# Expert blocks in two passes over the batches, with the first half's token sums made during the second pass

## The chip, the cores and the metric

The kernel runs on one core of a Trainium2 chip, in float32. The metric is the device time of one execution in microseconds (us). The engines are TensorE (PE in the rows; PEld is its weight load), VectorE (DVE), ScalarE (ACT), GpSimd (POOL) and SyncE (SP), which here only issues transfers. Sixteen DMA engines move the data.

## The reference, cut to what matters

16 batches of 512 tokens with 256 features each are normalised, go through 16-head causal attention, and beside it through a mixture of 32 experts: each token chooses 4 of them.

```python
topk_scores, topk_idx = jax.lax.top_k(scores, TOPK)                  # TOPK = 4, E = 32
topk_scores = topk_scores / jnp.clip(topk_scores.sum(axis=-1, keepdims=True), 1e-12, None)
h = jax.nn.silu(jnp.einsum('nd,ehd->neh', flat, gate_w)) * jnp.einsum('nd,ehd->neh', flat, up_w)
expert_out = jnp.einsum('neh,edh->ned', h, down_w)
sel = jnp.take_along_axis(expert_out, topk_idx[:, :, None], axis=1)
out = (sel * topk_scores.astype(flat.dtype)[:, :, None]).sum(axis=1)
out = out + jax.nn.silu(flat @ sgate_w.T) * (flat @ sup_w.T) @ sdown_w.T
...
x = x + attention(xn) + ffn(xn)
```

The output has 8192 rows (tokens) of 256 values: the input, plus attention, plus the shared expert, plus four weighted rows of chosen experts.

## The kernel before, in words

There are three stages one after the other, and each starts when every engine has left the one before it.

**Phase A** (`phase_a`) loops over the 16 batches: layer norm, attention, the shared expert, the routing. For each batch it stores input + attention + shared expert to `sum_dram` (8192 x 256). It also copies each token's normalised row, with its weight and its number token*4+j, to the regions of its four experts in the DRAM tensor `values`, by indirect transfers of GpSimd. A region is filled in the order of the batches. `counts` (an [128, 32] tile) holds how many rows each expert has so far; the steps `exps`/`rank_a`/`rank_b` of VectorE read and raise it once for each batch (L818, L840). The order of these steps between the attention steps is written out by hand in `ORDER`; TensorE, VectorE and ScalarE each take it in this order.

**Phase BC** (`phase_bc`) first works out a plan: the number of 128-row blocks of each expert (`nb_f`, L1364 to L1367), a transpose and a running sum with small matmuls, and then, for each of NBLOCK = 288 block numbers, the block's `place` in `values` and its `expert` (L1378 to L1395, a chain of operations on one row of 288 values, where each waits for the one before). 288 is the most blocks there can be (8192*4/128 + 32); block numbers beyond the real ones point to a blank block whose rows' numbers are out of bounds, so that nothing is stored for them. All 32 experts' weights lie in SBUF.

Then the 288 blocks run in a pipeline over five engines. For block n:
- SP loads it to `xg[n % 16]` (L1195), 129 KB, in groups of four blocks (`stage`), each after block n - 16 has left the same buffer's partner `yb` (a wait for `y_out`).
- TensorE transposes it (`xT`, L1293), VectorE copies the transpose to `x_t` (`front`, L1402), TensorE makes gate and up (`gu`, L1304), ScalarE the tanh (L1213), VectorE the three operations of `stage` (L1409, L1410 and L1415, which writes `hw`), TensorE the transpose of `hw` (`hT`, L1312), ScalarE its copy, TensorE the down product (`y`, L1318), ScalarE its copy to `yb` (L1227).
- GpSimd scatters the 128 rows to row token*4+j of `y_dram` (L1266, indirect).

TensorE's order is xT(n+1), gu(n), hT(n-1), y(n-2). VectorE's is front(n+1), stage(n), front(n+2), stage(n+1) and so on. Both have two buffers for each intermediate. The blocks are written as 16 ahead of a loop, LOOPS = 8 turns of a loop over BODY = 32 blocks, and 16 behind it. Once in each turn SP also loads an eighth of `sum_dram` (1 MB) to the tile `sums` (L1200).

**Phase D** (`phase_d`) goes over 64 tiles of 128 tokens: SP loads the tile's 512 rows of `y_dram` (512 KB, L1459), VectorE adds them up in three operations (L1478, L1480, and L1484 with `sums`), ScalarE's queue stores 128 KB of output (L1467). Four tiles are in flight.

Of the kernel before, what the change touches and what calls it, by code (L numbers as in the profile page):

```python
# [34 lines left out]
P = 128  # L35
# [23 lines left out]
NBLOCK = TOKENS * TOPK // P + E  # L59
BLANK = E * RB + 3 * TOPK  # L60
# [117 lines left out]
def block_kernel(nc, x, wqkvr, wo, wgu_s, wd_s, bias, wgu_e, wd_e, rope_cos, rope_sin, out):  # L178
# [5 lines left out]
    with ctx:  # L184
# [9 lines left out]
        counts = sb("counts", [P, E])  # L194
# [7 lines left out]
        phase_a(nc, sb, sem, ident, iota_e, counts, we_gu, we_d, ps_g, ps_u, ps_av, x, wqkvr, wgu_e, wd_e, wo, wgu_s, wd_s, bias,  # L202
                rope_cos, rope_sin, values, sum_dram)
        phase_bcd(nc, sb, sem, ident, iota_e, counts, we_gu, we_d, ps_g, ps_u, ps_av, values, sum_dram, y_dram, out)


def phase_a(nc, sb_, sem, ident, iota_e, counts, we_gu, we_d, ps_g, ps_u, ps_av, x, wqkvr, wgu_e, wd_e, wo, wgu_s, wd_s, bias,
            rope_cos, rope_sin, values, sum_dram):
    stack = ExitStack()
    with stack:  # L210
# [99 lines left out]
        dest_f = sb("dest_f", [P, NT * TOPK])  # L310

# [144 lines left out]
        def _(pool):  # L456
# [25 lines left out]
            const(pool.memset(counts[:], 0.0))  # L482
# [180 lines left out]
        def _(dve):  # L663
            front = Chain(dve, dve_front, 2 + 3 + 3 * 3 + 6 + 7, passed_dve)
# [127 lines left out]
            def route(b, step, env):  # L792
# [25 lines left out]
                front.link(b, nc.vector.tensor_tensor(base[:], counts[:], region[:], ALU.add))  # L818

# [13 lines left out]
            def rank_b(b, step, env):  # L833
# [6 lines left out]
                nc.vector.tensor_tensor(counts[:], counts[:], ps_g[bank][:, NT * E:(NT + 1) * E], ALU.add  # L840
# [269 lines left out]
def phase_bcd(nc, sb_, sem, ident, iota_e, counts, we_gu, we_d, ps_g, ps_u, ps_av, values, sum_dram, y_dram, out):  # L1110
    outer = ExitStack()
    with outer:

        sums = sb_("sums_in", [P, TOKENS // P, D], F32, outer)
        phase_bc(nc, sb_, sem, ident, iota_e, counts, we_gu, we_d, ps_g, ps_u, ps_av, values, sum_dram, y_dram, sums)
        phase_d(nc, sb_, sem, y_dram, sums, out)


def phase_bc(nc, sb_, sem, ident, iota_e, counts, we_gu, we_d, ps_g, ps_u, ps_av, values, sum_dram, y_dram, sums):
    stack = ExitStack()  # L1120
    with stack:
        def sb(name, shape, dt=F32):
# [4 lines left out]
        nb_i = sb("nb_i", [P, E], I32)  # L1127
        nb_f = sb("nb_f", [P, E])
        nb_c = sb("nb_c", [E, 3])
        tri = sb("tri", [E, E])  # L1130
        one_c = sb("one_c", [E, 1])
        yb_all = sb("yb_all", [P, 16, D])
        plan_rows = yb_all[:, :, :].rearrange("p k n -> p (k n)")
        blk_i, past = plan_rows[0:E, 0:NBLOCK], plan_rows[0:E, NBLOCK:2 * NBLOCK]
        row_f = plan_rows[0:1, 2 * NBLOCK:5 * NBLOCK].rearrange("p (r n) -> p r n", r=3)
# [24 lines left out]
                                                      ("xt_sb", "tanh_sb", "gate_sb", "h_sb", "ht_sb", "y_sb")]  # L1160
        block = stack.enter_context(nc.Block())
        BODY = 2 * NR
        LOOPS = (NBLOCK - 2 * NR) // BODY
        assert NBLOCK == 2 * NR + LOOPS * BODY

        def expert_loop(eng, stage, once=None):

            for n in range(NR):
                stage(n, n, True)
            with eng.Fori(0, LOOPS) as i:  # L1170
                for k in range(BODY):
                    stage(i * BODY + NR + k, k % NR, False)
                    if once and k == NR:
                        once(i)
            for n in range(NBLOCK - NR, NBLOCK):
                stage(n, n % NR, False)
# [4 lines left out]
        def _(sp):  # L1181
# [71 lines left out]
        def _(pool):  # L1253
            pool.iota(blk_i[:], pattern=[[1, NBLOCK]], base=0, channel_multiplier=0,
                      allow_small_or_imprecise_dtypes=True).then_inc(c_pool, 1)
            pool.memset(one_c[:], 1.0).then_inc(c_pool, 1)
            pool.memset(tri[:], 0.0).then_inc(c_pool, 1)
            pool.wait_ge(c_pool, 3)

            pool.affine_select(out=tri[:], in_=tri[:], compare_op=ALU.is_ge, fill=1.0, base=-1,  # L1260
                               pattern=[[-1, E]], channel_multiplier=1).then_inc(c_pool, 1)
# [266 lines left out]
```

## Time and profile before

| | |
|---|---|
| median of 3 runs | 1935.46 us (1932.69 to 1936.52) |
| the profiled execution's own time | 1937.33 us |
| its span (first to last instruction) | 1935.5 us |
| phase A, to its last transfer issue | 0 to 1286 us |
| plan | 1291.5 to 1302.7 us |
| blocks, first transpose to last scatter | 1306.5 to 1801.7 us |
| phase D, from its first transfer issue | 1811.2 to 1935.5 us |

The profile is one execution; all positions are in us from the start of its span. Busy digits are tenths of each of 40 equal slices of 48.4 us. In the rows, "A <- B" behind an idle time says what ended that idle time; "issue" is time in which the engine waited for nothing that the profile shows. The idle time that matters is only that of the engine which sets the pace of a stage.

### The profile page before, as it was taken

To read this page: it belongs to the slowest core of one execution; us is meant where nothing else is said; L and a number is where in the kernel's file an instruction comes from. 1 tells how busy PE (TensorE), PEld (TensorE's weight loads), DVE (VectorE), ACT (ScalarE), POOL (GpSimd) and SP (SyncE) were. 2 spreads that over 40 slices of the span, in tenths; PEclk is the share of its full clock that TensorE was granted. 3 is DMA by queue.
4 is the path that set the end of the run, shared out by engine and by line. 5 is a ranking of instruction groups with operands and counts; after the bars stand their busy time and mean duration, and the time that the engine had idled before them with its cause. 6 is when DMAs were issued, how large, how long until landed. Compare 5 with 4: busy or idle time off the path is not lost. (4 is left out here: it accounts for less than half of the span.)

```text
span 1935.5 us, 43303 instructions
## 1 busy us (share of the span) xinstructions
PE 1694.9 (88%) x11825; PEld 1053.8 (54%) x11826; DVE 1361.4 (70%) x3462; ACT 792.4 (41%) x1667; POOL 709.0 (37%) x714
## 2 busy tenths in 40 slices
PE   5999999999999999999999999659999999999100
PEld 2455455554554554555545545337888888888100
DVE  5977877878778778788787786425666666666487
ACT  2544445345345444453453453314445444444000
POOL 4432423323324334233242242104556555555100
PEclk8999999999999999999999998679999999999655
DMA  7273372561652734725617536765555555554599
GB/s 140 74 129 62 97 120 49 116 103 49 122 72 82 125 59 100 120 46 116 95 55 126 69 85 109 204 184 163 170 172 176 170 172 168 166 170 124 190 350 328
DMA packets 171118, 253.08 MB, mean 131 GB/s; under 512 B 24758, under 2 KB 120895, under 8 KB 171073
## 3 DMA queue, kind: packets, MB, share of 16 engines
q1 hardware_dynamic: 123136, 164.14, 40.9%
q0 software_dynamic: 26112, 67.42, 9.8%
q10 hardware_dynamic: 21824, 20.98, 3.5%
q8 instruction: 21, 0.34, 0.1%
q14 instruction: 25, 0.20, 0.0%
HBM read 112.54 MB, written 92.70 MB: 106 GB/s over the span
## 5 line engine op out<-in xcount | busy, mean ns | idle before, releaser
L746 DVE TENSOR_REDUCE neg<-ps_u 128x2 f32<-128x768 f32 (+3 forms) x384 | 389.7, 1042 | 66.6 <-PE ps_u L999 61.7
L531 POOL DMA_INDIRECT values<-we_gu,slot x256 | 249.7, 975 | 397.3 <-ACT we_gu L603 229.3
L1266 POOL DMA_INDIRECT y_dram<-yb_all,xg x288 | 282.9, 982 | 226.4 <-issue 188.0
L977 PE MATMUL ps_g<-we_gu 128*128 128x512 f32 x512 | 253.8, 625 | 0.0
L623 ACT ACTIVATE probs<-ps_u 128x1024 f32<-128x1024 f32 x160 | 160.1, 1023 | 166.2 <-PE ps_u L1040 166.2
L993 PE MATMUL ps_u<-k_st,q_st 48*128 48x128 f32 (+3 forms) x1024 | 178.4, 394 | 42.9 <-ACT we_d L623 26.2
L623 ACT ACTIVATE we_d<-ps_u 128x1024 f32<-128x1024 f32 x160 | 159.5, 1020 | 105.5 <-PE ps_u L1040 95.8
L521 POOL TENSOR_TENSOR we_gu<-we_d,we_gu 128x512 fp32r<-128x512 f32 x64 | 81.7, 1287 | 289.1 <-ACT we_gu L571 289.1
L993 PEld LDWEIGHTS ps_u<-k_st,q_st 48*128 48x128 f32 x1024 | 88.6, 190 | 159.4 <-DVE neg L746 76.9
L1318 PE MATMUL ps_u<-we_d,h_t 128*128 x576 | 173.7, 383 | 0.0
L1026 PE MATMUL ps_u<-q_st,k_st 50*128 50x512 f32 (+3 forms) x1024 | 159.1, 374 | 13.4 <-DVE neg L746 8.4
L1409 DVE TENSOR_SCALAR wh<-xg 128x1 f32<-128x1 f32 x288 | 44.3, 154 | 174.7 <-ACT tnh L1213 152.1
L1026 PEld LDWEIGHTS ps_u<-q_st,k_st 50*128 50x128 f32 x1024 | 83.2, 189 | 149.6 <-issue 51.0
L1304 PE MATMUL ps_g<-we_gu,x_t 128*128 x576 | 150.2, 384 | 4.8 <-issue 4.8
L1304 PE MATMUL ps_av<-we_gu,x_t 128*128 x576 | 149.2, 382 | 1.5 <-issue 1.5
L977 PEld LDWEIGHTS ps_g<-we_gu 128*128 128x128 f32 x512 | 90.1, 193 | 81.6 <-issue 76.7
L595 ACT ACTIVATE we_gu<-ps_g 128x512 f32<-128x512 f32 x64 | 37.8, 590 | 235.1 <-PE ps_g L977 235.1
L1402 DVE COPY x_t<-ps_g 128x256 f32<-128x256 f32 x288 | 120.4, 418 | 11.1 <-PE ps_g L1293 9.4
L958 PE MATMUL ps_g<-we_gu 128*128 128x512 f32 x256 | 127.0, 619 | 0.0
L1070 PE MATMUL ps_u<-w_d,hid 128*128 128x256 f32 x512 | 124.3, 392 | 0.0
L1227 ACT ACTIVATE yb_all<-ps_u 128x256 f32<-128x256 f32 x288 | 110.3, 383 | 31.2 <-PE ps_u L1318 4.9
L512 POOL TENSOR_TENSOR we_d<-we_d 128x512 f32<-128x512 f32 x64 | 81.8, 1279 | 104.4 <-DVE we_d L716 101.5
(174 smaller groups left out, 2882.8 us busy)
## 6 DMA issues: line engine op xcount, KB each, us to landing
xg<-values SPq DMA_DIRECT2D x288, 129.0 KB
ys<-y_dram SPq DMA_DIRECT2D x64, 512.0 KB, 5.4
q_st<-we_gu SPq DMA_DIRECT2D x192, 128.0 KB, 5.5
k_st<-we_gu SPq DMA_DIRECT2D x192, 128.0 KB, 8.0
we_gu<-x SPq DMA_DIRECT2D x16, 512.0 KB, 11.6
xres<-x SPq DMA_DIRECT2D x16, 512.0 KB, 10.6
sum_dram<-osum SPq DMA_DIRECT2D x16, 512.0 KB, 10.1
we_gu<-wgu_e ACTq DMA_DIRECT2D x16, 512.0 KB, 5.8
```

Of the source, the lines that this page charges most:

```text
L531: pool.indirect_dma_start(values[:, :], bass.IndirectOffsetOnAxis(ap=slot[:, k:k + 1], axis=0), xs[:, t % 2, j, :], None).then_inc(scatter ...
L623: nc.scalar.activation(probs[g % 2][:, u, :], ps_u[env[1][step][0]][:, :, :].rearrange("p a n -> p (a n)"), ACT.Exp, scale=SCALE).then_inc ...
L746: nc.vector.tensor_reduce(neg[:, g % 2, i, :, k0:k0 + nk], ps[:, :, 0:nk * n].rearrange("p a (k n) -> p a k n", n=n), AX.X, ALU.max, negat ...
L958: ins = nc.tensor.matmul(ps[:, :], w_qkvr[:, c, lo:lo + P], xn_t[:, c, :], start=(c == 0), stop=(c == KC - 1))
L977: ins = nc.tensor.matmul(ps[:, :], w_gu[:, c, lo:lo + P], xn_t[:, c, :], start=(c == 0), stop=(c == KC - 1))
L993: nc.tensor.matmul(ps[:, a, k * n:(k + 1) * n], q_st[rows, h, i * P:(i + 1) * P], k_st[rows, h, 0:n], start=(k == 0), stop=False, skip_gro ...
L1026: nc.tensor.matmul(ps[:, a, lo:lo + n], k_st[rows, h, kt * P:(kt + 1) * P], q_st[rows, h, kt * P:SEQ], start=(lo == 0), stop=False, skip_g ...
L1070: nc.tensor.matmul(ps[:, t // 2, (t % 2) * D:(t % 2 + 1) * D], hid[:, m, t * P:(t + 1) * P], w_d[:, m, :], start=(t % 2 == 0 and m == 0), ...
L1266: pool.indirect_dma_start(y_dram[:, :], bass.IndirectOffsetOnAxis(ap=ent[k][:, 0:1], axis=0), yb[k][:, :], None, bounds_check=TOKENS * TOP ...
L1304: ins = nc.tensor.matmul(ps_gu[s][:, 0:2 * HE], x_t[s][:, c * P:(c + 1) * P], w_gu[:, bass.ds(e, 1), c, :], start=(c == 0), stop=(c == KC ...
L1318: nc.tensor.matmul(ps_y[s][:, 0:D], h_t[s][:], w_d[:, bass.ds(e, 1), :], start=True, stop=True).then_inc(y_ps, 1)
L1402: nc.vector.tensor_copy(x_t[s][:], ps_x[s][:, 0:D]).then_inc(xt_sb, 1)
```

## The change

Blocks are ordered by pass first and expert second. There are now 64 virtual experts: the first 32 are the blocks that hold at least one row of the first eight batches, the others the rest of each expert's blocks. Phase A keeps a second count `early`, which is raised for the first eight batches only. The number of real blocks stays what it was, since an expert's early blocks are its first ones and its late blocks the rest of the same region. At most HBLOCK = 160 block numbers belong to the first pass.

From block 176 on (loop turns 5, 6 and 7, and the last 16 blocks), the first 32 of the 64 token tiles are summed: SP loads a tile's 512 rows of `y_dram` and its rows of `sum_dram`, VectorE does the three adds, placed behind `stage` of one block each (in the last 16 blocks two of them behind the same block), and SP stores the result. One tile goes with four blocks, in the last 16 blocks with two. Phase D then has 32 tiles instead of 64, and the loads of `sums` are half as large. The diff, cut to its core:

```diff
...
+HTOK = TOKENS // 2
+HTILE = HTOK // P
+HBLOCK = HTOK * TOPK // P + E
...
+        both = sb("both_counts", [P, 2, E])
+        early, counts = both[:, 0, :], both[:, 1, :]
...
+                front.link(b, nc.vector.tensor_scalar(in_half[:], dest_f[:, 0:1], float(HTOK * TOPK), None, ALU.is_lt))
...
+                new = ps_g[bank][:, NT * E:(NT + 1) * E]
+                nc.vector.scalar_tensor_tensor(out=early[:], in0=new, scalar=in_half[:, 0:1], in1=early[:], op0=ALU.mult,
+                                               op1=ALU.add)
+                nc.vector.tensor_tensor(counts[:], counts[:], new, ALU.add
                                         ).then_inc(S["ranked"], 1)
...
+        sums = sb_("sums_in", [P, HTILE, D], F32, outer)
...
+NYS, NSUM = 4, 8
...
+        VE = 2 * E
+        nb_i = sb("nb_i", [P, 2, E], I32)
+        nb_f = sb("nb_f", [P, 2, E])
+        run_r = sb("run_r", [P, 3, VE])
+        first_r = sb("first_r", [P, VE + 1])
+        nb_c = sb("nb_c", [VE, 4])
+        tri = sb("tri", [VE, VE])
+        one_c = sb("one_c", [VE, 1])
+        ys_h = [sb(f"ys_h{i}", [P, TOPK, D]) for i in range(NYS)]
+        sum_h = [sb(f"sum_h{i}", [P, D]) for i in range(NSUM)]
         yb_all = sb("yb_all", [P, 16, D])
         plan_rows = yb_all[:, :, :].rearrange("p k n -> p (k n)")
...
+        H0 = HBLOCK // BODY
+        PER = BODY // 4
+        assert NBLOCK == 2 * NR + LOOPS * BODY and HBLOCK == H0 * BODY
+        assert (LOOPS - H0) * PER + PER == HTILE
...
-                nt = TOKENS // P // LOOPS
+                nt = HTILE // LOOPS
                 sp.dma_start(sums[:, bass.ds(i * nt, nt), :],
-                             sum_dram.rearrange("(t p) d -> p t d", p=P)[:, bass.ds(i * nt, nt), :]
+                             sum_dram[HTOK:TOKENS, :].rearrange("(t p) d -> p t d", p=P)[:, bass.ds(i * nt, nt), :]
                              ).then_inc(sums_in, 16)
-            expert_loop(sp, stage, sums_part)
+
+            def out_half(t, s):
+
+                sp.wait_ge(added_h, t + 1)
+                hold(sp, passed_s)
+                sp.dma_start(out[bass.ds(t * P, P), :], sum_h[s][:, :]).then_inc(stored_h[s], 16)
+
+            def tile_half(t, s, first, second):
+
+                if not first:
+                    out_half(t - NYS, (s - NYS) % NSUM)
+                if not second:
+                    sp.wait_ge(stored_h[s], (t - s) * (16 // NSUM))
+                    hold(sp, passed_s)
+                sp.dma_start(ys_h[s % NYS][:, :, :], y_dram[bass.ds(t * (P * TOPK), P * TOPK), :].rearrange(
+                    "(p j) d -> p j d", j=TOPK)).then_inc(ys_in[s % NYS], 16)
+                sp.dma_start(sum_h[s][:, :], sum_dram[bass.ds(t * P, P), :]).then_inc(sum_in[s], 16)
+
+            def loop_part(i, tiles, second):
+                for k in range(BODY):
+                    stage(i * BODY + NR + k, k % NR, False)
+                    if k == NR:
+                        sums_part(i)
+                    if tiles and k % 4 == 0:
+                        tile_half((i - H0) * PER + k // 4, k // 4, second and k < 4 * NYS, second)
+            for n in range(NR):
+                stage(n, n, True)
+            with sp.Fori(0, H0) as i:
+                loop_part(i, False, False)
+            loop_part(H0, True, True)
+            with sp.Fori(H0 + 1, LOOPS) as i:
+                loop_part(i, True, False)
+            for n in range(NBLOCK - NR, NBLOCK):
+                stage(n, n % NR, False)
+                if n % 2 == 0:
+                    s = (n - (NBLOCK - NR)) // 2
+                    tile_half(HTILE - PER + s, s, False, False)
+            for t in range(HTILE - NYS, HTILE):
+                out_half(t, t % NSUM)
             sp.wait_ge(sums_in, 16 * LOOPS)
...
+            pool.memset(run_r[:], 0.0).then_inc(c_pool, 1)
+            pool.memset(first_r[:], 0.0).then_inc(c_pool, 1)
             pool.memset(tri[:], 0.0).then_inc(c_pool, 1)
-            pool.wait_ge(c_pool, 3)
+            pool.wait_ge(c_pool, 5)
...
-            nc.tensor.transpose(ps_g[0][0:E, 0:P], nb_f[:], ident[:]).then_inc(plan_pe, 1)
+            for r in range(3):
+                ins = nc.tensor.transpose(ps_g[0][0:VE, r * P:(r + 1) * P], run_r[:, r, :], ident[:])
+            ins.then_inc(plan_pe, 1)
...
-            nc.vector.tensor_copy(nb_f[:], nb_i[:]).then_inc(plan, 1)
+            link(nc.vector.tensor_copy(nb_f[:], nb_i[:]))
+            dve.wait_ge(c_pool, 5)
+            nc.vector.tensor_copy(first_r[:, E:VE], nb_f[:, 0, :])
+            nc.vector.tensor_copy(run_r[:, 0, 0:E], nb_f[:, 0, :])
+            nc.vector.tensor_scalar(run_r[:, 2, E:VE], nb_f[:, 1, :], float(CB), None, ALU.is_gt)
+            link(nc.vector.tensor_tensor(run_r[:, 0, E:VE], nb_f[:, 1, :], nb_f[:, 0, :], ALU.subtract))
+            link(nc.vector.tensor_tensor(run_r[:, 1, :], run_r[:, 0, :], first_r[:, 1:VE + 1], ALU.subtract))
+            nc.vector.tensor_tensor(run_r[:, 1, :], run_r[:, 1, :], first_r[:, 0:VE], ALU.add).then_inc(plan, 1)
             dve.wait_ge(plan_pe, 1)
-            nc.vector.tensor_copy(nb_c[:, 0:1], ps_g[0][0:E, 0:1]).then_inc(plan, 1)
+            nc.vector.tensor_copy(nb_c[:, 0:3], ps_g[0][0:VE, 0:3 * P].rearrange("p (r n) -> p r n", r=3)[:, :, 0]
...
+            link(nc.vector.tensor_scalar(row_f[:, 3, :], ps_g[0][0:1, 0:NBLOCK], float(E), float(-E), ALU.is_ge, ALU.mult))
+            link(nc.vector.tensor_tensor(row_f[:, 3, :], row_f[:, 3, :], ps_g[0][0:1, 0:NBLOCK], ALU.add))
...
+            def half_a(t, s):
+                y4 = ys_h[s % NYS]
+                dve.wait_ge(ys_in[s % NYS], (t - s % NYS) * (16 // NYS) + 16)
+                nc.vector.tensor_tensor(y4[:, 0:2, :], y4[:, 0:2, :], y4[:, 2:4, :], ALU.add).then_inc(half_h, 1)
+
+            def half_b(t, s):
+                y4 = ys_h[s % NYS]
+                dve.wait_ge(half_h, 2 * t + 1)
+                nc.vector.tensor_tensor(y4[:, 0, :], y4[:, 0, :], y4[:, 1, :], ALU.add).then_inc(half_h, 1)
+
+            def half_c(t, s):
+                dve.wait_ge(half_h, 2 * t + 2)
+                dve.wait_ge(sum_in[s], (t - s) * (16 // NSUM) + 16)
+                nc.vector.tensor_tensor(sum_h[s][:], sum_h[s][:], ys_h[s % NYS][:, 0, :], ALU.add).then_inc(added_h, 1)
+
+            def loop_part(i, tiles):
+                for k in range(BODY):
+                    front(i * BODY + NR + k + 1, (k + 1) % NR, False)
+                    stage(i * BODY + NR + k, k % NR, False)
+                    if tiles and k % 4 < 3:
+                        [half_a, half_b, half_c][k % 4]((i - H0) * PER + k // 4, k // 4)
             front(0, 0, True)
             for n in range(NR):
                 front(n + 1, (n + 1) % NR, n + 1 < NR)
                 stage(n, n, True)
-            with dve.Fori(0, LOOPS) as i:
-                for k in range(BODY):
-                    front(i * BODY + NR + k + 1, (k + 1) % NR, False)
-                    stage(i * BODY + NR + k, k % NR, False)
+            with dve.Fori(0, H0) as i:
+                loop_part(i, False)
+            with dve.Fori(H0, LOOPS) as i:
+                loop_part(i, True)
             for n in range(NBLOCK - NR, NBLOCK):
                 if n + 1 < NBLOCK:
                     front(n + 1, (n + 1) % NR, False)
                 stage(n, n % NR, False)
-
-
-def phase_d(nc, sb_, sem, y_dram, sums, out):
+                s = (n - (NBLOCK - NR)) // 2
+                if n % 2 == 0:
+                    half_a(HTILE - PER + s, s)
+                else:
+                    half_b(HTILE - PER + s, s)
+                    half_c(HTILE - PER + s, s)
...
-        NTILE = TOKENS // P
+        NTILE = HTILE
...
+        y_late, out_late = y_dram[HTOK * TOPK:TOKENS * TOPK, :], out[HTOK:TOKENS, :]
...
```

## Rows read from the trace of the kernel before

**Rows 1.** The page: busy tenths in 40 slices.

```profile
PE   5999999999999999999999999659999999999100
DMA  7273372561652734725617536765555555554599
```

**Rows 2.** Windows: us, busy of PE, PEld, DVE, ACT, POOL, PE clock, DMA share, GB/s.

```profile
1400.00:1500.00 100.00, 98.18 (x536) 81.74 (x535) 61.33 (x239) 49.50 (x179) 58.93 (x60) 1.00 0.56 174
1780.00:1790.00 10.00, 10.00 (x57) 8.49 (x56) 6.18 (x24) 5.04 (x19) 5.89 (x6) 1.00 0.03 2
1816.00:1933.00 117.00, 0.00 (x0) 0.00 (x0) 95.92 (x191) 0.00 (x0) 0.00 (x0) 0.50 0.98 347
```

**Rows 3.** Tile `xg`: scatters (ns min/median/max, first and last start), and landing of its loads.

```profile
L1266 POOL DMA_INDIRECT y_dram<-yb_all,xg x288: 982/982/1011, 1315.0 to 1800.7; - x144
...
DMA to landing us min/median/max: 2.1/2.6/4.0
```

**Rows 4.** Tiles `ys` and `res` of phase D, in the same form.

```profile
L1478 DVE TENSOR_TENSOR red<-ys x64: 682/692/693, 1815.2 to 1931.3; 128x512 f32<-128x512 f32 x64
...
DMA to landing us min/median/max: 3.9/5.4/6.3
...
L1484 DVE TENSOR_TENSOR res<-red,sums_in x64: 424/424/426, 1816.3 to 1932.6; 128x256 f32<-128x256 f32 x64
```

**Rows 5.** Timeline of one block period: start, duration, instruction, idle before it.

```profile
1321.17 0.98 POOL L1266 DMA_INDIRECT y_dram<-yb_all,xg  x1 [0.65 <-issue]
...
1321.68 0.35 DVE L1415 SCALAR_TENSOR_TENSOR hw<-gt,wh,ps_av 128x128 f32<-128x128 f32 x1
1321.95 0.42 DVE L1402 COPY x_t<-ps_g 128x256 f32<-128x256 f32 x1
1322.20 0.14 PEld L1312 LDWEIGHTS ps_u<-ident,hw 128*128 128x128 f32 x1
...
1322.62 0.28 ACT L1213 ACTIVATE tnh<-ps_g 128x128 f32<-128x128 f32 x1 [0.70 <-PE ps_g L1304]
...
1322.79 0.98 POOL L1266 DMA_INDIRECT y_dram<-yb_all,xg  x1 [0.65 <-issue]
1322.93 0.15 DVE L1409 TENSOR_SCALAR wh<-xg 128x1 f32<-128x1 f32 x1 [0.56 <-ACT tnh L1213]
...
1323.07 0.30 PEld L1304 LDWEIGHTS ps_av<-we_gu,x_t 128*128 128x128 f32 x2
```

**Rows 6.** Timeline of the first tile's last two adds in phase D.

```profile
1815.89 0.42 DVE L1480 TENSOR_TENSOR red<-red 128x256 f32<-128x256 f32 x1
1816.35 0.43 DVE L1484 TENSOR_TENSOR res<-red,sums_in 128x256 f32<-128x256 f32 x1
```

**Rows 7.** Timeline of TensorE where a loop turn ends (its worst two pauses).

```profile
1389.58 1.13 PE L1304 MATMUL ps_g<-we_gu,x_t 128*128 x4 [0.52 <-issue]
...
1393.59 0.33 PE L1312 MATMUL ps_u<-ident,hw 128*128 128x128 f32 x1 [0.54 <-issue]
```

**Rows 8.** Timeline of the plan.

```profile
1292.42 0.18 DVE L1367 CAST nb_f<-nb_i 128x32 f32<-128x32 int32 x1
...
1292.66 0.40 PE L1277 MATMUL ps_g<-ident,nb_f 128*32 128x128 f32 x1 [7.87 <-DVE nb_f L1367]
...
1297.91 0.45 DVE L1379 SCALAR_TENSOR_TENSOR yb_all<-ps_g,yb_all 1x288 f32<-1x288 f32 x1
1298.39 0.45 DVE L1382 TENSOR_SCALAR yb_all<-ps_av 1x288 f32<-1x288 f32 x1
```

**Rows 9.** Phase A: `counts`, and TensorE's waits for VectorE from 700 to 1200 us.

```profile
L840 DVE TENSOR_TENSOR counts<-counts,ps_g x16: 186/186/189, 33.3 to 1174.1; 128x32 f32<-128x32 f32 x16
...
PE ps_u L993 <- DVE neg L746: 5.0, 7, 2.5
```

**Rows 10.** Timeline of phase A: VectorE with two SBUF inputs during GpSimd's indirect transfer.

```profile
1042.00 0.97 POOL L531 DMA_INDIRECT values<-we_gu,slot  x1 [0.30 <-issue]
...
1042.49 0.18 DVE L758 TENSOR_TENSOR neg_p<-neg,neg_p 128x16 fp32r<-128x16 f32 x1
```

More of the change, by code:

```diff
@@ L200, in block_kernel, with phase_a @@
         ps_av = ctx.enter_context(nc.psum_tensor("ps_av", [P, 512], F32))
-        phase_a(nc, sb, sem, ident, iota_e, counts, we_gu, we_d, ps_g, ps_u, ps_av, x, wqkvr, wgu_e, wd_e, wo, wgu_s, wd_s, bias,
+        phase_a(nc, sb, sem, ident, iota_e, both, we_gu, we_d, ps_g, ps_u, ps_av, x, wqkvr, wgu_e, wd_e, wo, wgu_s, wd_s, bias,
                 rope_cos, rope_sin, values, sum_dram)
-        phase_bcd(nc, sb, sem, ident, iota_e, counts, we_gu, we_d, ps_g, ps_u, ps_av, values, sum_dram, y_dram, out)
-def phase_a(nc, sb_, sem, ident, iota_e, counts, we_gu, we_d, ps_g, ps_u, ps_av, x, wqkvr, wgu_e, wd_e, wo, wgu_s, wd_s, bias,
+        phase_bcd(nc, sb, sem, ident, iota_e, both, we_gu, we_d, ps_g, ps_u, ps_av, values, sum_dram, y_dram, out)
+def phase_a(nc, sb_, sem, ident, iota_e, both, we_gu, we_d, ps_g, ps_u, ps_av, x, wqkvr, wgu_e, wd_e, wo, wgu_s, wd_s, bias,
             rope_cos, rope_sin, values, sum_dram):
     stack = ExitStack()
+    early, counts = both[:, 0, :], both[:, 1, :]
     with stack:
@@ L310, in phase_a @@
         dest_f = sb("dest_f", [P, NT * TOPK])
+        in_half = sb("in_half", [P, 1])
         xs = in_gu([P, 2, TOPK, ROW])
@@ L663, in _ @@
         def _(dve):
-            front = Chain(dve, dve_front, 2 + 3 + 3 * 3 + 6 + 7, passed_dve)
+            front = Chain(dve, dve_front, 2 + 3 + 3 * 3 + 6 + 8, passed_dve)
             back = Chain(dve, dve_chain, NG + NG + 5, passed_dve)
@@ L1107, in _, with phase_bcd, phase_bc @@
                       "down": down, "oproj": oproj, "rank": rank})
-def phase_bcd(nc, sb_, sem, ident, iota_e, counts, we_gu, we_d, ps_g, ps_u, ps_av, values, sum_dram, y_dram, out):
+def phase_bcd(nc, sb_, sem, ident, iota_e, both, we_gu, we_d, ps_g, ps_u, ps_av, values, sum_dram, y_dram, out):
     outer = ExitStack()
     with outer:
[L1114 to L1119, printed above, removed]
+        sums = sb_("sums_in", [P, HTILE, D], F32, outer)
+        stored_h = [sem(f"stored_h{i}") for i in range(NSUM)]
+        phase_bc(nc, sb_, sem, ident, iota_e, both, we_gu, we_d, ps_g, ps_u, ps_av, values, sum_dram, y_dram, sums, out, stored_h)
+        phase_d(nc, sb_, sem, y_dram, sums, out, stored_h)
+NYS, NSUM = 4, 8
+def phase_bc(nc, sb_, sem, ident, iota_e, both, we_gu, we_d, ps_g, ps_u, ps_av, values, sum_dram, y_dram, sums, out, stored_h):
     stack = ExitStack()
@@ L1160, in phase_bc @@
                                                       ("xt_sb", "tanh_sb", "gate_sb", "h_sb", "ht_sb", "y_sb")]
+        ys_in = [sem(f"ys_in{i}") for i in range(NYS)]
+        sum_in = [sem(f"sum_in{i}") for i in range(NSUM)]
+        half_h, added_h = sem("half_h"), sem("added_h")
         block = stack.enter_context(nc.Block())
@@ L1429, in _, with phase_d @@
                 stage(n, n % NR, False)
-def phase_d(nc, sb_, sem, y_dram, sums, out):
+                s = (n - (NBLOCK - NR)) // 2
[4 more added lines that the diff above has]
+                    half_c(HTILE - PER + s, s)
+def phase_d(nc, sb_, sem, y_dram, sums, out, stored_h):
     stack = ExitStack()
     with stack:
-        NTILE = TOKENS // P
+        NTILE = HTILE
         ND = 4
@@ L1466, in store @@
                 act.wait_ge(added, n + 1)
-                act.dma_start(out[bass.ds(n * P, P), :], res[k][:, :]).then_inc(stored[k], 16)
+                act.dma_start(out_late[bass.ds(n * P, P), :], res[k][:, :]).then_inc(stored[k], 16)
             tiles(act, store)
@@ L1470, in _ @@
                 act.wait_ge(stored[k], 16 * NTILE // ND)
+            for k in range(NSUM):
+                act.wait_ge(stored_h[k], 16 * HTILE // NSUM)
         @block.vector
```

47 lines of the change are left out of this document (18 added, 29 removed).

## The prediction

> **What bounds the kernel now.** I read the busy slices first [rows 1]. TensorE is at nine tenths or more in all of phase A and of the blocks, and at nothing in the last three slices, where the DMA engines are at nine. So there are two TensorE stages and one DMA stage, and the change moves work from the one kind to the other.
>
> Windows next [rows 2]. In a stretch of blocks TensorE is busy 98% of the time at the full granted clock (1.00), VectorE 61%, the DMA engines 56%. In phase D the DMA engines are at 98% with 347 GB/s and VectorE does nothing but the adds. A part taken out of phase D therefore saves DMA time at phase D's rate; placed among the blocks it costs nothing as long as DMA time and VectorE time are to be had there, and as long as no wait gets into TensorE's order.
>
> The pace of each stage: phase D's last add of a tile starts 64 times from 1816.3 to 1932.6 [rows 4], 116.3/63 = 1.846 us for one tile. The blocks' scatters start 288 times from 1315.0 to 1800.7 [rows 3], 485.7/287 = 1.692 us for one block. In an undisturbed period scatters are 1.62 us apart [rows 5]. The difference, 0.07 x 287 = 20 us, comes mostly at the ends of the 8 loop turns (about 2.5 us each), where TensorE pauses with nothing to wait for that the profile shows [rows 7].
>
> **Part 1: 32 tiles fewer in phase D.** Its start (first loads, 1811.2 to the first add at 1815.2) and its end stay; 32 tiles x 1.846 = **-59.1 us**. The other 32 tiles have the same sizes and the same bound. The output stores of the first pass are long done when phase D waits for them, except the last four, which start as the blocks end and hold 0.5 MB.
>
> **Part 2: number of blocks.** An expert's late blocks are its blocks less its early ones, so the real blocks are as many as before, the sum is over the same regions, and 288 numbers are run either way. **0.** SBUF holds all weights, so that going over the experts twice loads nothing again.
>
> **Part 3: the adds among the blocks.** Their prices are 0.69, 0.42 and 0.42 us [rows 4, 6], with 0.46 from the second's start to the third's where they follow each other [rows 6]. VectorE has 0.56 us of idle time in a period [rows 5], between the copy to `x_t` and the first operation of the next `stage`. The adds go between `hw` and that copy, so the copy and all of the next `stage` are queued behind them, and TensorE waits for the copy (`gu`) and for `hw` (`hT`). The slack from the rows: `hw` ends at 1321.68 + 0.35 = 1322.03 and its weight load starts at 1322.20, slack 0.17. The copy ends at 1322.37, its user starts at 1323.07, slack 0.70. The tanh ends at 1322.90 and `wh` starts 0.03 later, so a hand-over is about 0.05.
> - First add (0.69): the copy then ends at about 1323.06, just when it is needed; the next `stage` starts 0.13 late and its `hw` is 0.13 late, inside 0.17. Cost 0 to 0.1 us.
> - Second or third add alone (0.42): inside 0.56. Cost 0.
> - Second and third together (0.46 + 0.42 = 0.88), in 8 of the last 16 blocks: the copy ends 0.18 after it is needed, with the hand-over 0.2. Cost 0.2 us, and what VectorE is late beyond that (0.88 - 0.56 = 0.32) is within that shift plus 0.17.
>
> Sum: 32 x 0.05 + 8 x 0.2 = 3.2. From below: 0, if the order absorbs it. From above, all beyond the idle 0.56 is lost: 32 x 0.13 + 8 x 0.32 = 6.7. I take **+3**.
>
> Do the adds wait for their loads? SP issues a tile's loads right after it has seen block n-13 scattered, and VectorE adds behind block n; TensorE is four blocks ahead of a scatter, so some 9 blocks or 15 us are between, against 5.4 us of landing in phase D [rows 4]. The tile's buffer is free in time: SP waits for the add of tile t-4, which VectorE did at block n-14. In the last 16 blocks a tile goes with two blocks, and a load is issued after the add of tile t-4, 7 blocks or 11 us ahead; the loads of blocks 280 to 287 queue behind such waits on SP and keep 7 blocks' lead too, against 2.6 us to 5 us. Those are the blocks in which the DMA engines do nothing now (share 0.03, [rows 2]). No wait. **0.**
>
> **Part 4: DMA time.** Four blocks take 6.5 us, of which the DMA engines are busy 0.56 x 6.5 = 3.6 us. A tile of phase D (640 KB) takes 1.846 x 0.98 = 1.81 us of them; here it is 768 KB, as `sum_dram`'s rows come singly: 2.2 us. Together 5.8 of 6.5, a share of 0.89. Less room, but no bound. The gathers of blocks are issued some 12 blocks (19 us) ahead and land in 2.6 us [rows 3]; even twice the 5.4 us of phase D would be hidden. What is not hidden by any buffer are the loop ends. If they need a transfer (of code), it now queues behind 512 KB loads, and the landing time doubles as from 2.6 to 5.4: up to 2.5 us more at each of 3 or 4 loop ends, 0 to 9. I take **+1.5**, as I see no transfer named there.
>
> The Trainium skill, Runtime: NRT & Kernel Launch, Instruction fetch mechanics, says that a taken branch outside the sequencer's window makes it fetch the target page by DMA before it goes on; that agrees with the pauses' place [rows 7], and by it the loop-end term would be nearer 9 than 1.5.
>
> **Part 5: the plan.** All of it is on the path, with nothing beside it. VectorE's operations of 32 columns come 0.24 apart (1292.42 to 1292.66) and one on 288 columns 0.48 [rows 8]. Added: three unlinked and three linked small ones (3 x 0.15 + 3 x 0.23 = 1.15), the width 64 instead of 32 (0.15), two on 288 columns (0.96), two transposes (up to 0.4 each, less when pipelined: 0.5). Removed: one small one (0.18). Together **+2.6**, from 2.0 to 3.2. GpSimd's two more fills lie beside VectorE's first operations.
>
> **Part 6: phase A.** Two more small VectorE operations per batch, 0.19 [rows 9] plus 0.15 and a wait for itself: 16 x 0.38 = 6.1 us of VectorE. TensorE sets the pace and waited for VectorE at its dearest place 5.0 us in 500 [rows 9]; so few of them reach it. From 0 to 6.1; I take **+1**, by that row.
>
> **Sum.** -59.1 + 3 + 1.5 + 2.6 + 1 = -51.0. The profiled execution took 1937.3, so 1886.3 in its own terms; it stands 1.9 above the median of the runs, so **1884.4 us**. Its own range: the low ends give -59.1 + 2.0 = -57.1 (1878.3), the high ends -59.1 + 6.7 + 9 + 3.2 + 6.1 = -34.1 (1901.3); all high ends together are unlikely, so 1878 to 1894.
>
> **Rivals.**
> - *VectorE's adds set the pace.* For it: at the first add VectorE has 1.06 + 0.69 = 1.75 us of work in a 1.62 us period. Against it: over four blocks it has 4 x 1.06 + 1.53 = 5.8 of 6.5. It would take something that lengthens the adds. GpSimd's indirect transfer is the candidate: one runs from 1321.17 to 1322.15 in each period [rows 5], and the add would start near 1322.0. If the add had to wait for its end, that is 0.15 us for each of 96 adds, 14.4, and with it the slack is used up: 14.4 + 6.7 = 21 in place of 3. Time 1902. But in phase A an operation with two SBUF inputs started at 1042.49, inside such a transfer (1042.00 to 1042.97), and took 0.18 us [rows 10]; so it did not wait. 9 in 100.
> - *Contention at the loop ends and on gathers.* The loop ends cost 9, and the gathers or scatters come late in bursts for another 5 to 15 (as the share of 0.89 is a mean): 1895 to 1908. 10 in 100.
> - *Slower: the DMA engines become the bound of the second pass.* A group of four blocks is then as long as its transfers. The place is the 32 groups of the first half's tiles. The change loses when these cost the 55 us that part 1 saves after parts 5 and 6, 1.7 us a group, thus a group's transfers 8.2 us instead of 5.8. A tile's 768 KB would have to take 4.6 us of all 16 engines, instead of 2.2. At that price, and somewhat beyond it, the time is 1940 to 1950. Nothing in phase D's rate [rows 2] speaks for it except that there no scatter writes `y_dram` at the same time. 3 in 100.
> - *The change does not do what it says*: the first adds wait until the first pass is really over, and VectorE stands still in front of its queue for the whole of what was saved. Block 159's scatter is waited for ahead of block 172's load, and real early blocks are near 144 of 160. 1 in 100, near 1935.
> - *Better than forecast* (loop ends and adds free, phase D's tiles a little cheaper): 1874 to 1878. 4 in 100.
>
> The Trainium skill, SBUF — State Buffer, Who interferes with whom, speaks against the change: a VectorE instruction with two SBUF inputs contends with a GpSimd instruction that reads SBUF, and one blocks the other. The row of phase A does not show it for the indirect transfer, and so by the rule the result would be the first rival's 1902, by the row 1884.
>
> **How the numbers follow.** My forecast has 73 in 100. The range 1877 to 1903 takes in most of the forecast's, the first rival's and the contention's cases and leaves out some 12 in 100. What this kernel's measurement can tell from no change is about 0.2% (4 us). Faster by more than that: 73 + 9 + 10 + 4 = 96, less a little of the contention's tail, 95; the same 1; slower 4.
>
> **What would show it in the profile after.** Phase D's adds: 32 tiles at 1.85 us apart, about 59 us less from its first load to the end. The scatters: still 288; 1.62 apart up to block 160 as before, and in the second pass TensorE at 97% or more; a group of four blocks with a tile up to 0.1 us longer. The adds 0.69, 0.42, 0.42 with little idle time ahead of them that a DMA ended. DMA share near 0.9 in loop turns 5 to 7. The plan 2.6 us longer from its first operation to the first transpose. Phase A's last transfer issue at 1286 to 1288. What would prove me wrong: TensorE below 95% in the second pass (adds or their port), pauses at the last loop ends well above 2.5 us (contention), waits of VectorE for tile loads, or an add longer than in phase D.

## The result, and the profile after

| | before | after |
|---|---|---|
| median | 1935.17 us (8 runs, 1932.69 to 1939.76) | 1873.95 us (8 runs, 1871.53 to 1876.16) |
| profiled execution, its span | 1937.33, 1935.5 us | 1872.82, 1871.0 us |

The ratio is 0.9681 (95% interval 0.967 to 0.9692): 3.2% faster. The forecast was 1884.4 us with a range from 1877 to 1903. The sign and most of the size came, but the time lies 3 us below the range.

Where the 64.5 us of the span went, from the two timelines (us):

| part | before | after | change | forecast |
|---|---|---|---|---|
| phase A, to the last add of the last batch | 1284.8 | 1269.4 | **-15.5** | +1 |
| from there to the plan's first instruction | 6.7 | 6.2 | -0.5 | 0 |
| plan's first instruction to the first scatter | 23.5 | 26.9 | +3.4 | +2.6 |
| first to last scatter | 485.7 | 493.2 | +7.5 | +4.5 |
| last scatter to phase D's first load | 10.5 | 10.2 | -0.3 | 0 |
| phase D from there | 124.3 | 65.2 | -59.1 | -59.1 |

The page after, slices of 46.8 us:

```profile
PE   4999999999999999999999999685999999999930
DMA  7273461753725617437266173684555555788959
```

Windows after, in the form of [rows 2]: the second pass, the last 16 blocks, phase D.

```profile
1600.00:1700.00 100.00, 98.40 (x529) 80.69 (x530) 78.70 (x279) 49.10 (x177) 57.08 (x59) 1.00 0.81 250
1775.00:1790.00 15.00, 14.82 (x79) 11.61 (x77) 14.39 (x49) 7.24 (x27) 8.39 (x9) 1.00 0.62 185
1811.00:1868.00 57.00, 0.00 (x0) 0.00 (x0) 46.42 (x93) 0.00 (x0) 0.00 (x0) 0.50 0.96 341
```

In the second pass VectorE is at 79% and the DMA engines at 81%, and TensorE is still at 98%. In the last 16 blocks VectorE is at 14.39 of 15 us: full. Tiles after, in the form of [rows 3, 4]:

```profile
L1329 POOL DMA_INDIRECT y_dram<-yb_all,xg x288: 982/982/1047, 1302.4 to 1795.6; - x144
...
L1582 DVE TENSOR_TENSOR red<-ys x32: 683/691/693, 1809.7 to 1866.7; 128x512 f32<-128x512 f32 x32
...
L1588 DVE TENSOR_TENSOR res<-red,sums_in x32: 424/424/426, 1810.8 to 1868.0; 128x256 f32<-128x256 f32 x32
```

Phase D: (1868.0 - 1810.8)/31 = 1.845 us a tile, as before. A period with the first add, VectorE and weight loads, to lay beside [rows 5]:

```profile
1645.55 0.98 POOL L1329 DMA_INDIRECT y_dram<-yb_all,xg  x1 [0.65 <-issue]
...
1646.07 0.35 DVE L1489 SCALAR_TENSOR_TENSOR hw<-gt,wh,ps_g 128x128 f32<-128x128 f32 x1
1646.33 0.69 DVE L1496 TENSOR_TENSOR ys_h<-ys_h 128x512 f32<-128x512 f32 x1
1646.93 0.42 DVE L1476 COPY x_t<-ps_g 128x256 f32<-128x256 f32 x1
1647.31 0.15 DVE L1483 TENSOR_SCALAR wh<-xg 128x1 f32<-128x1 f32 x1
...
1647.49 0.73 PEld L1369 LDWEIGHTS ps_g<-we_gu,x_t 128*128 128x128 f32 x4
```

The copy ends at 1647.35 and is used at 1647.49; the 0.56 us of idle time are gone, and nothing is late by more than some hundredths. In the last 16 blocks two adds follow each other:

```profile
1777.70 0.73 PEld L1369 LDWEIGHTS ps_g<-we_gu,x_t 128*128 128x128 f32 x4
...
1779.55 0.73 PEld L1369 LDWEIGHTS ps_av<-we_gu,x_t 128*128 128x128 f32 x4 [0.19 <-issue]
...
1781.20 0.73 PEld L1369 LDWEIGHTS ps_g<-we_gu,x_t 128*128 128x128 f32 x4
```

1.85 and 1.65 us instead of 1.62 each: +0.26 for the pair of blocks, where 0.25 was forecast.

The surprise is phase A. VectorE's last add of two batches that follow each other, before and then after:

```profile
498.22 0.69 DVE L788 TENSOR_TENSOR osum<-ps_u,xres 128x512 f32<-128x512 f32 x1 [0.85 <-PE ps_u L1079]
...
574.35 0.69 DVE L788 TENSOR_TENSOR osum<-ps_u,xres 128x512 f32<-128x512 f32 x1 [0.85 <-PE ps_u L1079]
```

```profile
492.30 0.69 DVE L794 TENSOR_TENSOR osum<-ps_u,xres 128x512 f32<-128x512 f32 x1 [0.85 <-PE ps_u L1089]
...
567.47 0.69 DVE L794 TENSOR_TENSOR osum<-ps_u,xres 128x512 f32<-128x512 f32 x1 [0.85 <-PE ps_u L1089]
```

76.13 and 75.17 us, and so in nearly every batch, although VectorE has two operations more. Over batches 2 to 15 that is 1067.7 against 1056.2 us. The one thing the change does to phase A beside the two operations: `both_counts` has 256 bytes per partition where `counts` had 128, so every later SBUF tile lies 128 bytes higher. The next rows are 10 us in which the DMA engines are full. The only transfers in them are the copies of the next batch's q and k within SBUF (to `q_st` and `k_st`, 2048-byte rows, 16 partitions for each transfer), before and then after:

```profile
561.40:571.40 10.00, 10.00 (x73) 7.10 (x72) 4.66 (x14) 2.06 (x3) 2.51 (x2) 1.00 1.07 122
```

```profile
554.50:564.50 10.00, 10.00 (x73) 7.08 (x72) 4.83 (x15) 2.06 (x3) 2.52 (x2) 1.00 1.08 127
```

The same work beside it, the DMA engines full both times, 122 against 127 GB/s.

### The profile page after: what moved, and what is told of

It is laid out like the page before. It is cut to its first block and busy times, and to the rows that moved or that the text cites. A ratio compares the mean times of both kernels' runs of the same rounds, so it can differ in the third digit from the quotient of the medians.

```text
span 1871.0 us, 43234 instructions
## 1 busy us (share of the span) xinstructions
PE 1695.1 (91%) x11827; PEld 1050.3 (56%) x11828; DVE 1357.6 (73%) x3501; ACT 794.3 (42%) x1667; POOL 709.7 (38%) x716
```

## The experiments

Ratios are to the kernel before on the same chip, with 95% intervals. Batch periods and block turns are read from the timelines of the profiled executions.

### Phase A: address, operations, or something else

Kernel before, counts in a tile of 256 bytes:

```diff
-        counts = sb("counts", [P, E])
+        both = sb("both_counts", [P, 2, E])
+        counts = both[:, 1, :]
```

> The kernel before, in which only the tile of the counts is 256 bytes wide for each partition instead of 128; nothing else is edited, so every later SBUF tile lies 128 bytes higher, as in the changed kernel. Theory (place): phase A's copies from SBUF to SBUF run at 127 instead of 122 GB/s at the shifted addresses, the next batch's x lands about 1 us sooner in each batch, and phase A loses about 1 us a batch: plan starts near 1276 instead of 1291.5, time 1920 (-15, between -12 and -17). Rival (the two added VectorE operations shift the order of phase A): no change, within 2 us of before. Rival (code position, chip or run): no change either, and then the other three runs have to tell.

0.9953 (0.9934 to 0.9971); the medians on this chip are 1938.1 us before and 1927.1 us here. Batches of 75.16 us. An unused 128 bytes make the kernel 9 us faster by the ratio, 11 by the medians. That is less than the 15 expected: batches 2 to 15 gain 11.2 us in the profile, the first and last nothing.

Kernel before with phase A's two added operations, their tiles at the end:

```diff
+        in_half = sb("in_half", [P, 1])
+        early = sb("early", [P, E])
...
+                front.link(b, nc.vector.tensor_scalar(in_half[:], dest_f[:, 0:1], float(TOKENS // 2 * TOPK), None, ALU.is_lt))
...
+                nc.vector.scalar_tensor_tensor(out=early[:], in0=new, scalar=in_half[:, 0:1], in1=early[:], op0=ALU.mult,
+                                               op1=ALU.add)
```

> The kernel before, with phase A's two added VectorE operations for each batch (the flag of the first half and the count early), whose two tiles are allocated behind all others of phase A, so that no tile moves; the count is not used. Theory (place): between 0 and +6 us, as forecast for this part, near +1; phase A keeps its 76.2 us a batch. Rival (operations): -15 us, 75.1 us a batch.

1.0001 (0.9991 to 1.001). The operations cost nothing that can be measured and bring nothing.

Changed kernel with phase A's tiles at their old addresses:

```diff
-        iota_e = sb("iota_e", [P, E])
...
         in_half = sb("in_half", [P, 1])
+        iota_e = sb("iota_e", [P, E])
```

> The changed kernel, with the 128-byte tile iota_e moved behind phase A's other tiles, so that all of phase A's tiles are back at the addresses of the kernel before; nothing else differs. Theory (place): phase A is back at 76.2 us a batch, time about 1889 (+15 on the changed kernel's 1874), ratio to before 0.976. Rival (operations or code position): stays at 1874, ratio 0.968.

0.9734 (0.9716 to 0.9752). Times 1935.2 that is 1883.7 us, where the forecast for the change was 1884.4. That they are so near is partly luck: in this run's profile the blocks take 8.3 us more than before, where 4.5 were forecast. Most batches are back at 76.1 to 76.4 us, the copies at 122 GB/s:

```profile
560.60:570.60 10.00, 10.00 (x73) 7.09 (x72) 4.82 (x15) 2.06 (x3) 2.52 (x2) 1.00 1.07 122
```

Which tiles' address? Source alone (256 bytes for the counts, `bias_bc` moved behind), then destination alone (`bias_bc` with 256 bytes):

```diff
+        both = sb("both_counts", [P, 2, E])
+        counts = both[:, 1, :]
...
-        bias_bc = sb("bias_bc", [P, E])
...
         dest_f = sb("dest_f", [P, NT * TOPK])
+        bias_bc = sb("bias_bc", [P, E])
```

> The kernel before, with a 256-byte tile for the counts, and the 128-byte tile bias_bc moved behind phase A's other tiles: the tile from which q_st and k_st are copied lies 128 bytes higher, q_st, k_st and the tiles behind them stay. If the source's address counts: 75.2 us a batch and about 1927. If the destination's counts: 76.1 us and 1937.

```diff
-        bias_bc = sb("bias_bc", [P, E])
+        bias_bc = sb("bias_bc", [P, 2 * E])[:, 0:E]
```

> The kernel before, with 256 instead of 128 bytes for bias_bc: the source of the copies to q_st and k_st stays, q_st, k_st, xres, osum and all tiles behind them lie 128 bytes higher. The mirror of the run with the source shifted: about 1927 if the destination's address counts, 1937 if the source's does; half each if both do.

Source: 0.9977 (0.9966 to 0.9987), copies at 122 GB/s, batches of 76.1 to 76.4 as before. Destination: 0.9921 (0.9905 to 0.9938), most batches between 75.2 and 75.8 us; batches 2 to 15 take 1059.7 us, where the kernel before has 1067.7, the source run 1068.3 and the run with both moved 1056.4. So it is the destination's side: alone it brings 8 of the 11 us, the source alone nothing. The source run's 4 us by the ratio are not in those batches; in its profile the last batch is 1.6 us shorter and the plan starts 1.4 us sooner behind it, and why stays open. The edit moves `xres` and `osum` by the same 128 bytes as `q_st` and `k_st`. The rows above show that the copies are faster; that no other moved tile has a part in the time was not tried.

Which property of the address? `q_st` began at byte 127008, which is 32 above a multiple of 4096 (the changed kernel: 160 above). Three more places, by a wider or narrower gap ahead of it, such as:

```diff
-        bias_bc = sb("bias_bc", [P, E])
+        bias_bc = sb("bias_bc", [P, E + 120])[:, 0:E]
```

> The kernel before, with 32 more bytes ahead of q_st: q_st and k_st start at a multiple of 64 bytes (127040) instead of 32 above one (127008). If the start within a 64-byte line is what slows the copies, this is as good as the shift by 128 bytes or better: ratio 0.990 or less, copies at 127 GB/s or more. If 128 bytes matter through a larger period (the old start lies 32 bytes above a multiple of 4096), it stays near 1.0.

> The same with 480 more bytes: q_st starts at 127488, a multiple of 512. Aligned and away from the 4096 boundary: if either matters, ratio 0.990 or less; if only the old kernel's distance of 128 helped by chance of some bank, anything between 0.99 and 1.0.

> The kernel before, with q_st 32 bytes lower, at 126976, a multiple of 4096 (the 128-byte tile bias_bc lies behind phase A's other tiles instead, and 96 bytes are left empty in its place). If the line of 64 bytes matters, as fast as the run with 32 more bytes; if nearness to a multiple of 4096 is what slows the copies, ratio near 1.0 while the run with 480 more bytes is at 0.99.

0.9957 (0.9941 to 0.9974), 0.9926 (0.9908 to 0.9944) and 0.9927 (0.9908 to 0.9947). A copy-bound window of the last:

```profile
555.90:565.90 10.00, 10.00 (x73) 7.08 (x72) 4.65 (x14) 2.06 (x3) 2.52 (x2) 1.00 1.08 129
```

The rate of the copies sorts all kernels. It is the mean of 12 such windows, one in each of 12 batches, 13 to 3 us ahead of the batch's last add:

| start of `q_st` above a multiple of 512 bytes | kernels | GB/s |
|---|---|---|
| 32 | before; operations only; changed at old addresses; x first; source only | 122.2 to 122.5 |
| 64 | 32 bytes more | 123.3 |
| 160 | 128 bytes more; destination only; changed (twice) | 125.2 to 125.8 |
| 0 | 480 more; 32 less; changed aligned (with and without cut add) | 129.8 to 130.4 |

Both of my readings beforehand were half wrong: a multiple of 64 bytes is not enough (123.3), and a multiple of 4096 is not bad (129.9, `q_st` at 126976). A start at a multiple of 512, `k_st` with it, is best here. No start was tried that is a multiple of 128 or 256 but not of 512, so which of these is needed stays open. The batches themselves get no shorter than 75.15 us, the same as at 160 above. What the aligned start adds in the profiles is the last batch: 95.7 to 96.1 us in all four of its runs, 97.1 to 101.6 at 160 and 98.2 to 102.9 at 32 (but 95.9 in the one run at 64).

The Trainium skill, DMA: Bandwidth & Descriptors, How a descriptor splits into AXI transactions, says that a descriptor is cut into 256-byte transactions and that one which does not start on a 256-byte boundary costs more beats. The rates at the destination agree with it in one point alone: the starts on a 256-byte boundary are fastest (130). Among the others the rate is higher the further the start lies above a boundary (122 at 32, 123 at 64, 126 at 160), and by that rule, which counts the bytes between the boundary and the start as lost, it should be lower. The source, moved from 128 above a 256-byte boundary onto one, changed nothing here (122.2 against 122.5), though by that rule it should have gained.

What the slower copies delay: I took it for the next batch's x, since VectorE's layer norm waits for it before (11.5 us in batches 2 to 15) and not after. Kernel before with x loaded first:

```diff
+                    if env[0].get((("xT", 0), 0)):
+                        x_load(b + 1)
                     sp.wait_ge(S["sums"], 2 * b)
                     sp.dma_start(xres[:, :, :], tokens(x, b)).then_inc(x_res, 16)
-                    if env[0].get((("xT", 0), 0)):
-                        x_load(b + 1)
```

> The kernel before, at its own addresses, in which SP issues the load of the next batch's x ahead of the load of this batch's xres instead of behind it. Theory (phase A's layer norm waits for x, and this late x is what TensorE loses about 1 us a batch to): x lands over 1 us earlier, so phase A takes about 75.2 us a batch as in the shifted kernels, time about 1927 (-8 to -13). Rival (x's landing is only a mark of something else in phase A that the addresses quicken): the wait of the layer norm goes, 76.1 us a batch stay, time 1937.

0.9993 (0.9983 to 1.0003), and batches 2 to 15 take 1070.0 us. My theory fell and the rival came true. The waits from 115 to 1180 us, of the kernel before and of this one (us in total, times, longest):

```profile
ACT we_gu L603 <- DMA values<-we_gu,slot: 44.5, 16, 3.4
DVE stats L677 <- DMA we_gu<-x: 11.5, 14, 1.5
```

```profile
ACT we_gu L603 <- DMA values<-we_gu,slot: 48.8, 16, 3.8
PE ps_u L1026 <- DVE neg L746: 7.9, 14, 0.9
PE ps_u L993 <- DVE neg L746: 5.7, 14, 0.4
```

x's wait is gone, ScalarE's wait for the scatter of the rows to `values` has grown, and TensorE still waits for VectorE 28 times, 13.6 us in total. On the same two lines TensorE waits 28 times and 11.1 us in the kernel before, but 8 times and 5.5 us in the changed kernel, where ScalarE's wait is 31.6 us. So the copies hold up more than x; that the scatters are the rest of it is argued from these waits, not shown.

### The blocks: adds, loads, or the code

Adds of one column (most of the first half's sums are left out), such as:

```diff
-                nc.vector.tensor_tensor(y4[:, 0:2, :], y4[:, 0:2, :], y4[:, 2:4, :], ALU.add).then_inc(half_h, 1)
+                nc.vector.tensor_tensor(y4[:, 0, 0:1], y4[:, 0, 0:1], y4[:, 2, 0:1], ALU.add).then_inc(half_h, 1)
```

> The changed kernel, whose three adds of a tile in the second pass work on one column instead of 512, 256 and 256 (so that most of these sums are left out); loads, stores, waits and the number of instructions are as in the changed kernel. Theory (VectorE has too little room): the 6 us that blocks 176 to 287 take longer than before (turns of 55.3 to 55.7 instead of 54.2, the tail 25.1 instead of 23.6) go down to 2 or less, time about 1869. Rival (DMA contention or the code of the loop ends): the 6 us stay, time 1874.

Loads of 32 columns once the tiles hold something:

```diff
+                w = D if first else 32
+                sp.dma_start(ys_h[s % NYS][:, :, 0:w], y_dram[bass.ds(t * (P * TOPK), P * TOPK), 0:w].rearrange(
```

> The changed kernel, in which the loads of the first half's tiles bring 32 instead of 256 columns after the first four (rows of y_dram) and eight (rows of sum_dram) tiles, so that those sums are not right; adds, waits and issues stay. Theory (the adds on VectorE cost the second pass its time, the DMA load nothing): 1874, the turns with tiles stay at 55.3 to 55.7 us. Rival (DMA contention, loop ends): 1869 or less, turns near 54.6.

Both:

> The changed kernel with adds of one column and loads of 32 columns (most of the first half's sums are left out). Theory (adds and DMA load together make the second pass dearer): turns with tiles at 54.2 to 54.7 and a tail of 23.6, a block stage of 487 us, as before plus one; ratio near 0.9655. Rival (something else, such as the longer code of VectorE's and SP's loops): block stage at 489 or more.

0.9659 (0.9643 to 0.9675), 0.9659 (0.9643 to 0.9675) and 0.9654 (0.9637 to 0.967). The theory came true for the adds. For the loads it missed: 0.9659 is 1869 us, the rival's time, not 1874. With both thin the block stage is 488.1 us, between theory and rival. The ratios do not separate the three, so I read the stages. The scatters' row of each, in this order:

```profile
L1329 POOL DMA_INDIRECT y_dram<-yb_all,xg x288: 982/982/1011, 1302.7 to 1791.0; - x144
```

```profile
L1331 POOL DMA_INDIRECT y_dram<-yb_all,xg x288: 982/982/1112, 1308.6 to 1799.5; - x144
```

```profile
L1331 POOL DMA_INDIRECT y_dram<-yb_all,xg x288: 982/982/1011, 1302.1 to 1790.3; - x144
```

| kernel | all blocks | blocks 144 to 272 | last 15 |
|---|---|---|---|
| before | 485.7 | 216.7 | 23.6 |
| changed | 493.2 | 221.4 | 25.1 |
| thin adds | 488.3 | 217.9 | 23.6 |
| thin loads | 490.9 | 219.2 | 25.1 |
| both thin | 488.1 | 217.9 | 23.6 |

Read against the last row, the adds cost 219.2 - 217.9 = 1.3 us over 24 tiles and 1.5 us in the last blocks, together 2.8 (forecast 3.2). The loads cost nothing with thin adds (217.9), but 2.2 us on top of full ones. 2.4 us remain with neither (488.1 - 485.7); about 1 of it lies in the four loop turns before any tile is summed (54.6 us each instead of 54.2 to 54.6). Each row is one profile. Three others with full adds and loads have 221.5, 222.2 and 222.8 us in blocks 144 to 272, so these splits hold to about 1 us.

The place of the time says more. At the end of each turn two gaps between scatters are long. Those of the four ends in blocks 144 to 272, and the rest of these blocks:

| kernel | at the four turn ends | elsewhere |
|---|---|---|
| before | 21.4 | 195.3 |
| changed | 22.4 | 199.1 |
| thin adds | 22.3 | 195.6 |
| thin loads | 21.4 | 197.8 |
| both thin | 22.3 | 195.6 |

Elsewhere the adds cost 2.2 us and the loads on top 1.3; with thin adds nearly nothing is lost. The turn ends vary from run to run (22.4 to 24.0 us in four profiles with full adds and loads). They are also longer where no tile is summed: 22.1 us before and 23.2 after in the first four turns. So about 2 of the 2.4 us that belong to neither lie at the turn ends. It was not tried whether that is VectorE's and SP's longer code.

First add cut in two, behind two blocks:

```diff
-                    if tiles and k % 4 < 3:
-                        [half_a, half_b, half_c][k % 4](
+                    if tiles:
+                        [part_a(0), part_a(1), half_b, half_c][k % 4](
```

> The changed kernel, with the first add of a tile (512 columns, 0.69 us) cut into two of 256 columns (0.42 us) behind two blocks, so that each of the four blocks of a tile carries one add that fits into VectorE's 0.56 us; in the last 16 blocks as before. Theory (the long add is what does not fit): turns with tiles go from 55.3 to 55.7 us to 54.8 or less, time 1 to 3 us below the changed kernel, ratio 0.967. Rival (any add costs, or DMA): ratio 0.968 or more, as there are now four adds instead of three.

0.9657 (0.9641 to 0.9673), but its block stage is 493.5 us: inconclusive. So on one chip, five rounds each, the changed kernel, the same with `q_st` at a multiple of 512, and that with the cut add:

```diff
-        bias_bc = sb("bias_bc", [P, E])
+        bias_bc = sb("bias_bc", [P, E + 88])[:, 0:E]
```

> The changed kernel unedited, on the same chip as the three below, as their measure. Ratio 0.968, with an interval that holds 0.9681.

> The changed kernel, with q_st, k_st and the tiles behind them 352 bytes higher, so that q_st starts at a multiple of 512 bytes (127488). Theory (start of the copies' destination): the changed kernel already runs most batches at the floor of 75.15 us, so a little is left, from the batches above it and from the last one: -1 to -5 us on the changed kernel, ratio 0.9655 to 0.9675. Rival (only the old kernel's start was bad): 0.968.

> The same, with the first add of a tile cut into two of 256 columns behind two blocks. If the cut is worth something it is up to 2 us below the run without it; the earlier run of the cut alone had no clear gain in its turns (54.9, 55.0, 56.5 and 55.3), so I expect the two within 2 us.

| kernel | median us | ratio | all blocks |
|---|---|---|---|
| changed | 1873.72 | 0.9678 (0.9664 to 0.9692) | 493.4 |
| aligned | 1872.69 | 0.9667 (0.9654 to 0.9681) | 494.3 |
| aligned, cut add | 1870.47 (1869.43 to 1871.93) | 0.9659 (0.9645 to 0.9673) | 491.0 |

The last is the fastest complete kernel of this study, 3.3 us below the changed and 2.2 below the aligned kernel. Its slowest run (1871.93) is below the changed kernel's fastest (1873.51), though the ratios' intervals overlap; against the aligned kernel (1871.37 to 1873.77) the runs overlap too, so that the cut add is worth something is likely but not shown. The aligned start brings little on top, as the changed kernel's batches are already at 75.15 us: beyond some rate the copies end in time.

## Why the prediction was wrong, point by point

- **Part 1** (phase D, -59.1): -59.1. Right.
- **Part 2** (number of blocks): 288 scatters, no block more. Right.
- **Part 3** (adds, +3): 2.8 with thin loads. Size and mechanism right as far as the adds stand alone; no add waits for its load. That full loads make them dearer it did not foresee (part 4).
- **Part 4** (DMA time, +1.5, up to 9): the loads' 2.2 us come only on top of full adds, and 2.4 us belong to neither, so 4.6 in the place of 1.5. Over all eight turn ends the long gaps add up to 43.6 us before, 45.6 after and 45.5 with both thin. So the place was right and 2 us are there, but transfers of tiles are not shown as the cause: they are there without the loads too. Nor is a fetch of code what makes the pauses of the kernel before: its trace shows no packet of the instruction queues between 1400 and 1775 us, and seven turns end in that stretch. The changed kernel has 13 such packets of 8 KB there, all behind 1600 us, while its turn ends are longer before that as well. The DMA share was forecast at 0.89 and is 0.81.
- **Part 5** (plan, +2.6): from its first instruction to the first block load 12.75 us before and 15.41 after, +2.7. Another 0.7 passed until the first scatter.
- **Part 6** (phase A, +1, between 0 and +6.1) **is the step that failed.** It priced the added operations, rightly near 0 (1.0001), and took everything else in phase A as fixed. It was -15.5 us. The tile made 128 bytes wider moved the destination of phase A's SBUF copies and the tiles behind it, and that is worth about 10 us: 0.9953 by itself, and 0.9734 against 0.968 when it is taken back. The other 4 to 5 us lie in the first and last batch (-1.2 and -2.8) and the start of the plan; between kernels with the same addresses these parts differ as much (last batch 97.7 in the changed kernel, 100.5 with the 128 bytes alone), and their cause stays open. How the faster copies shorten a batch is not shown in full either: it is not the wait for x alone.
- **Rivals.** None came: the time of "better than forecast" (1874) is met by the number alone, since neither loop ends nor adds were free. VectorE's adds do not wait for GpSimd's transfers: the one at 1646.33 starts while the scatter of 1645.55 runs, and all 32 take 0.68 to 0.69 us, as in phase D. So the rule by which the Trainium skill, SBUF — State Buffer, Who interferes with whom, spoke for the first rival does not show here. The range was too narrow below, since "better than forecast" held only free versions of the costed terms, and no gain from a stage that the diff hardly touches.

## What to carry to other kernels

When a stage is bound by transfers and another is not, moving part of the first under the second can pay most of its time: here 59.1 us were saved in phase D, and the blocks and the plan gave back 7.5 and 3.4. What the engine that takes over the arithmetic has idle in each period counts, and not only its average: the 8 tiles in the last 16 blocks, where VectorE is full, cost 1.5 us, and the 24 tiles before them 1.3 with thin loads and 3.5 with full ones. A tile whose size changes moves all tiles behind it: where DMA copies set the pace, compare the GB/s of the same stretch before and after, and try the destination's start at a multiple of 512 bytes. That alone gave 0.7% on the kernel before, by editing a size, but only 0.1%, within the noise, on the changed kernel, whose start was already a better one.

## What the runs showed of the hardware that was not expected

- SBUF-to-SBUF copies of 2048-byte rows with full DMA engines: 122 GB/s with the destination 32 bytes above a multiple of 512, 123 at 64, 125 to 126 at 160, 130 at 0. The source's start made no difference between the two tried.
- 128 bytes that nothing uses changed this kernel's time by 0.5% in one place and by 0.8% in another, more than the added operations of phase A and the adds among the blocks together.
- Transfers that are hidden when an engine has slack (217.9 us with thin adds, whether the loads are full or thin) are not quite so when it has none (221.4 to 222.8 in four profiles against 219.2 in one).
- The two gaps between scatters at a turn's end come to 5.4 to 5.8 us in the middle turns of the kernel before, instead of 2 x 1.62, with no instruction packet in the trace beside them.
